# Four banks of scores in one run ahead of the turns of the probabilities, in a cross-attention on TensorE

### What is the reference?

```python
q = rms_norm(x @ q_w + q_b, nq_s).reshape(B, S, H, D)
k_txt = rms_norm(txt_ctx @ k_w + k_b, nkt_s).reshape(B, -1, H, D)
v_txt = (txt_ctx @ v_w + v_b).reshape(B, -1, H, D)
out_txt = sdpa(q, k_txt, v_txt)
k_img = rms_norm(img_ctx @ ki_w + ki_b, nki_s).reshape(B, -1, H, D)
v_img = (img_ctx @ vi_w + vi_b).reshape(B, -1, H, D)
out_img = sdpa(q, k_img, v_img)
out = (out_txt + out_img).reshape(B, S, INNER)
return out @ o_w + o_b
```

### What was edited?

In both halves of the body, the scores of banks 2 and 3 move up behind banks 0 and 1, ahead of the first turn of the current probabilities. Turns 0 and 1, the small piece between (`turn_out` in the first half, `value_out` in the second) and turns 2 and 3 follow with no scores between them. The instructions, their sizes, the semaphores and the programs of the other engines stay as they are.

```diff
@@ TensorE, body(h), first half
-                for j in range(2):
+                for j in range(4):
                     scores_bank(h, 1, j)
                 for k in range(2):
                     turn_probs(h, 0, k)
                 if prev:
                     pe.wait_ge(s.d_y_added, h - 1)
                     turn_out(h - 1, 1)
-                for j in range(2, 4):
-                    scores_bank(h, 1, j)
                 for k in range(2, NG):
                     turn_probs(h, 0, k)
@@ second half
                 if nxt:
-                    for j in range(2):
+                    for j in range(4):
                         scores_bank(h + 1, 0, j)
                 for k in range(2):
                     turn_probs(h, 1, k)
@@
                     value_out(h - 1)
-                if nxt:
-                    for j in range(2, 4):
-                        scores_bank(h + 1, 0, j)
                 for k in range(2, NG):
                     turn_probs(h, 1, k)
```

### Where does the old version spend its time?

The page is one execution under the profiler, slowest core; times in us unless marked ns, Lnnn a source line. Parts: engine busy times, 40 slices in busy tenths (PEclk is TensorE's granted clock), DMA queues, the critical chain, the costliest instruction groups (busy, mean ns, idle before and its releaser), DMA issues.

```text
span 1067.5 us, 17921 instructions
## 1 busy us (share of the span) xinstructions
PE 934.0 (87%) x6021; PEld 829.9 (78%) x6021; DVE 604.8 (57%) x1498; ACT 487.7 (46%) x841; POOL 319.4 (30%) x598
## 2 busy tenths in 40 slices
PE   4978988988898856677999999999999999999666
PEld 3967777777787644556999999999999999999545
DVE  4248787768878755344555445545455545445444
ACT  3433656543656611136545455445455445455142
POOL 0000000000000000038777677777777774000000
PEclk8999999979999986589999999999999999999887
DMA  4560000000000010031011110111110111000400
GB/s 147 188 206 1 1 0 0 0 1 2 0 0 0 1 72 8 0 153 55 28 46 33 45 34 22 45 44 33 44 34 22 45 44 32 25 5 15 138 1 10
DMA packets 35026, 42.12 MB, mean 39 GB/s; under 512 B 4496, under 2 KB 28848, under 8 KB 34096
## 3 DMA queue, kind: packets, MB, share of 16 engines
q1 hardware_dynamic: 30768, 32.77, 9.9%
q0 software_dynamic: 1920, 4.72, 1.4%
q10 hardware_dynamic: 2304, 4.20, 1.0%
HBM read 33.53 MB, written 8.14 MB: 39 GB/s over the span
## 4 chain that ended last, share of the span: by engine, by line
PE 49%; DVE 2%; DMA 1%; SPq 0%; ACT 0%; issue 0%; DVEq 0%
PE ps_output L529 6%; PE ps_output L530 6%; PE ps_output L531 6%; PE ps_scores L531 5%; PE ps_scores L530 5%; PE ps_scores L529 5%; PE ps_transposed L902 5%; PE ps_misc L834 2%; PE ps_misc L937 2%; PE ps_misc L927 1%; PE ps_misc L946 1%; DMA bias<-in_L_attn_bo_dram 1%; PE ps_transposed L841 0%; PE ps_scores L1057 0%; PE ps_transposed L1045 0%; PE ps_transposed L1035 0%
## 5 line engine op out<-in xcount | busy, mean ns | idle before, releaser
L529 PE MATMUL ps_output<-c_hi,pT_hi 128*128 128x256 f32 x512 | 151.8, 296 | 0.1
L530 PE MATMUL ps_output<-c_hi,pT_lo 128*128 128x256 f32 x512 | 144.5, 282 | 0.0
L531 PE MATMUL ps_output<-c_lo,pT_hi 128*128 128x256 f32 x512 | 144.2, 282 | 0.0
L1198 ACT ACTIVATE aT_p_hi<-ps_transposed 128x512 fp32r<-128x512 f32 x128 | 71.6, 596 | 119.3 <-PE ps_transposed L661 119.1
L529 PE MATMUL ps_scores<-kT_hi,f_hi 128*128 128x512 f32 (+1 forms) x320 | 116.3, 364 | 1.3 <-DVE scores L1722 1.1
L438 POOL TENSOR_SCALAR ctx_t<-ctx_t,m_rest 128x256 f32<-128x256 f32 x2 | 1.9, 934 | 376.3 <-DVE x_resid L1546 376.3
L531 PE MATMUL ps_scores<-kT_lo,f_hi 128*128 128x512 f32 (+1 forms) x320 | 112.3, 351 | 0.0
L530 PE MATMUL ps_scores<-kT_hi,f_lo 128*128 128x512 f32 (+1 forms) x320 | 112.2, 351 | 0.0
L1538 DVE TENSOR_TENSOR aT_p_lo<-ps_transposed,aT_p_hi 128x512 fp32r<-128x512 f32 x128 | 83.6, 686 | 29.1 <-ACT aT_p_hi L1198 29.0
L529 PEld LDWEIGHTS ps_output<-c_hi,pT_hi 128*128 128x128 f32 x512 | 96.8, 189 | 1.0 <-issue 0.3
L530 PEld LDWEIGHTS ps_output<-c_hi,pT_lo 128*128 128x128 f32 x512 | 96.3, 188 | 0.8
(11 more groups left out here) (334 smaller groups left out, 2245.3 us busy)
## 6 DMA issues: line engine op xcount, KB each, us to landing
scratch_kw<-kst ACTq DMA_DIRECT2D x16, 256.0 KB, 3.6
kwT<-scratch_kw SPq DMA_DIRECT2D x16, 256.0 KB, 2.8
ctx_t<-in_ctx_dram SPq DMA_DIRECT2D x2, 1664.0 KB
gw<-in_L_xattn_k_w_dram SPq DMA_DIRECT2D x8, 256.0 KB, 3.0
gw<-in_L_xattn_ki_w_dram SPq DMA_DIRECT2D x8, 256.0 KB, 4.3
qw<-in_L_xattn_q_w_dram SPq DMA_DIRECT2D x1, 2048.0 KB, 8.0
r_bc<-scratch_r SPq DMA_DIRECT2D x2, 1024.0 KB, 5.8
vw<-in_L_xattn_v_w_dram SPq DMA_DIRECT2D x16, 128.0 KB, 2.2
```

Of the source, the lines that this page charges most:

```text
L529: mm(o, l_hi, r_hi, start=start, stop=False, skip_group_check=not group)
L530: mm(o, l_lo, r_hi, start=False, stop=False, skip_group_check=not group)
L531: return mm(o, l_hi, r_lo, start=False, stop=stop, skip_group_check=not group)
L1198: sc.activation(aT_p_hi[:, 4 * step:4 * step + 4, k, :], tp[:, step % 2, :].rearrange("p (t n) -> p t n", n=P), ACT.Copy).then_inc(s.pt_hi, 1)
```

### How fast was the old version?

| | before |
|---|---|
| median of 3 runs | 1069.48 us |
| the profiled execution, its time | 1069.24 us |
| its span | 1067.5 us |
| mean granted TensorE clock | 0.94 |
| TensorE busy (matmul) | 934.0 us, 87% |
| VectorE busy | 604.8 us, 57% |
| ScalarE busy | 487.7 us, 46% |
| GpSimd busy | 319.4 us, 30% |

### Did it help?

The edit cost 1.6% of the run time.

The changed kernel takes 1085.47 us (median of 4 runs, 1084.68 to 1090.38), the kernel before 1069.22 us (median of 4, 1067.49 to 1072.14). The ratio is 1.0159, 95% interval 1.0129 to 1.0188, so 16 us were lost. The profiled execution took 1084.68 us, with a span of 1082.9 us and a mean granted clock of 0.941.

A forecast was written before the change was run, and what follows sets the result against it. The prediction took TensorE alone to bound the cross-attention stage. Waits of 13.5 us in 15 heads plus about 2.5 for head 0 made 16 us lost; less 5 us for saved score entries, net +11: 1080 us, range 1072 to 1088.

The forecast's parts named there:

- Slower, and by a stall on the engine that sets the time: Cross-attention stage: TensorE, the only bound, waits for transposed buffers, so the kernel gets slower; 1080 us, chance of slower 0.72.
- One half waits, the other doesn't: Between turns: output transposes (0.35 us) leave a wait with batch 1's scores; the value product (1.55 us) leaves none.
- The size of the wait: Half with batch 1's scores, before the third turn: 0.7 us for the first buffer, 0.2 for the second, 0.9 in all.
- The second buffer: Half with batch 1's scores: second transposed buffer free at about T+2.5, T being the turns' start; TensorE waits 0.2 us.
- The rebate of 5 us for fewer entries into the scores: Run of scores no longer entered twice: up to 0.19 us saved in each of 32 halves, taken as 5 us.
- the loss of about 16 us: Cross-attention stage, waits for transposed buffers: 15 heads x 0.9 = 13.5 us, plus about 2.5 for head 0.
- The net of 11 us: Whole kernel: 16 us lost to waits against 5 us saved on entries into the scores, net +11 us.
- The way to a faster kernel that was named: Buffers come free some 0.5 us sooner and every saved re-entry counts in full: 1066 us; chance of faster 0.08.
- The later chain behind the scores: Second bias, maximum, last two subtractions start later behind the scores; two weighings still cover them, half a microsecond to spare.
- the 2.5 us that were put down for head 0: Head 0, which has no filler between the turns: about 2.5 us lost, added to the 13.5 us of 15 heads.

### Why was the prediction right in its mechanism, and where its sum was off?

- **The main cause of the loss.** The kernel has two PSUM buffers for transposed probabilities. TensorE turns them in four groups of four transposes, and the third group (the third turn) may start only when the first was copied by ScalarE and subtracted by VectorE. Before, two banks of scores, about 2.9 us, stood between the second and the third group. After the change, in the half of a head that takes batch 1's scores, only four transposes of the output stand there, 0.35 us. TensorE, which was busy for 100.00 of 100 us in this stage, now waits there in every head. The length of a head, from one update of the residual to the next, goes from 31.82 to 32.81 us, and the kernel from 1069.22 to 1085.47 us. With the scores split again in this half alone the kernel took 1072.86 us, at 31.86 us per head; with them split again in the other half alone, 1085.27 us, at 32.77. With a single bank of scores put back between the turns it took 1071.73 us, at 31.82 us per head.

- **Slower, and by a stall on the engine that sets the time.** This was forecast, with 1080 us and a range of 1072 to 1088, and is shown. The wait is genuine idle time: 0.88 us of added transposes per head, put into it, left the head at 32.80 us.

- **One half waits, the other doesn't.** The prediction said that the value product (eight matmuls, 1.55 us), which stands between the second and the third turn in the other half, would cover the wait there. It does: a run of four banks kept there alone leaves the head at 31.86 us, 0.04 above the kernel before.

- **The size of the wait was taken as 0.9 us and is 1.07 us.** The chain is copy 0.54 us, subtraction 0.64 us and three handovers. From the first transpose to the third turn it lasts 2.10 us (663.62 to 665.72); the prediction had 1.9. Its 0.1 us for handovers covers the first two (0.03 us to ScalarE and 0.09 to VectorE); the last, from the end of VectorE's subtraction (about 665.52) to TensorE's next transpose, is 0.20 us and was left out. The second buffer adds 0.19 us, as forecast with 0.2.

- **The rebate of 5 us for fewer entries into the scores: this step failed.** The prediction read the first score matmul behind fp32 work (0.58 us instead of 0.39, at most 0.19 us in each of 32 halves; it is 31, since the last head's second half takes no scores) as a cost that the change would take away. In the value half it isn't removed but moved: before, the next start after the value product came 1.55 us behind it and the one after that 0.19 us late; now the next start, a transpose, comes after 1.73 us (648.36 to 650.09), and the sum is the same to 0.01 us. The 0.04 us that this half loses shows behind it, mostly in the four transposes of the output that follow the turns, 0.40 us instead of 0.36. Only the other half, whose extra was 0.09 us (first two scores behind `turn_out` 0.32 us apart instead of 0.23), can have gained. So 1.07 - 0.09 = 0.98 us per head for the wait, against 0.95 measured with a run of four banks in that half alone and 0.99 with both, and the loss of about 16 us that the prediction had before its rebate was nearly the whole answer. The net of 11 us was too low by 5.

- **The way to a faster kernel that was named doesn't add up.** The prediction had the time fall to 1066 us if the buffers came free 0.5 us sooner and every entry saved counted in full. By its own terms 0.4 us of wait would still be left in each of 15 heads (0.2 us for each buffer) and 1.5 us in head 0 (2.5 less 0.5 in each half), 7.5 us in all, against at most 6 us saved. That gives about 1071 us, so no sum stood behind its chance of 0.08 for a faster kernel.

- **The later chain behind the scores.** The prediction held that bias, maximum and the last two subtractions, which now start later against the scores, stay covered by two weighings (the products of the turned probabilities with the context). The runs bear it out: with three banks ahead of the turns the head stays at 31.82 us, and in the changed kernel no wait of TensorE at a weighing is listed from 600 to 1010 us. The half a microsecond that it gave as margin was not measured.

- **The ends of the stage.** Head 0 has no value product, and its second half waits too: from 518.33 us, where its second turn has been issued, to 519.57 us, 1.24 us, inside the 2.5 us that were put down for head 0. Its first half loses time as well: from the first score of the stage to the first update of the residual the time grew from 71.0 to 74.4 us, of which about 1.0 is head 1's, so head 0 lost about 2.4 us and this term was right. From the first score of the stage to the last update of the residual the time grew from 517.9 to 534.8 us, by 16.9; the profiled stage began 1.6 us earlier than in the kernel before, for reasons that lie ahead of the change, and that leaves the 15.4 us by which the span grew.

- **Why nothing else filled the gap.** The Trainium skill states in "PSUM — Partial Sum Buffer", section "Engine vs sequencer instructions", that matmuls start and complete in program order. No run here tests it, since nothing that stood behind the third group was ready any sooner: the first weighing needs the same subtraction as the third group, and the next fold (four matmuls of the key weights with the query) may start only when ScalarE has copied the transposed output, which ends at 665.82 us, 0.1 us behind the start of the third group. What the gap could take was work that is ready and stands there in the program, as the 0.88 us of added transposes did.

```profile
665.22 0.60 ACT L1314 ACTIVATE oT_s<-ps_misc 128x512 f32<-128x512 f32 x1
```

- **What stays open.** The kernel with the first half split again is 3 us above the kernel before (interval 0 to 5). About 0.6 of them are in the steady heads (0.04 us each) and 1.5 around head 0. In its profiled execution the last two updates of the residual lie 11.03 us apart instead of 9.04, while the granted clock fell to 0.58 from 1005 to 1012 us. With the single bank put back they lie 10.58 us apart. In the kernel before the clock fell too, to 0.50 from 1005 us on, but there the last update had come at 1002.03. Why it fell where it did was not tried, nor where the 0.04 us more at the transposes of the output come from.

### What carries over to other kernels?

When work on a saturated in-order engine is reordered, count for every pair of double-buffered steps how long the other engines hold a buffer, handovers included, and what this engine has to do meanwhile. Here the need was about 1.2 us between the second turn and the third, and 0.35 us was offered where 2.9 had been; one bank of 1.4 us was enough in the run that had it. An extra that the first matmul behind another kind of work shows can be a cost of the passage, and moving the work can move the cost, as it did behind the value product: before it is counted as saved, look whether another passage takes its place. The Trainium skill, in "Perfetto Trace Analysis", section "Optimization Strategy", reads a gap that repeats on the engine that should be saturated as a possible sign that there isn't enough PSUM for the next tile; here it was that, two buffers for four groups, with a wait listed 13 times over 13 heads.

### What did the runs show that I had not expected?

The listed idle time is much smaller than the time lost: 0.63 us in each wait of the profile, against 0.99 us in the period of a head, since the modelled end of the last transpose hides part of the gap (0.63 listed, 0.88 by the starts) and the second, shorter wait isn't listed at all. The period of a repeated instruction, read from its start times, gave the loss to 0.01 us from a single trace, where the whole times of the same kernel before spread over 9.83 us (1064.06 to 1073.89).

The value product of eight matmuls issues in 1.55 us ahead of scores, whose first start is then 0.19 us late, and in 1.73 us ahead of transposes. Both ways cost the same in sum.
